# A mixer's side work reordered at the change of group, and attention's rope sum moved to GpSimd

**Trace summary.** The page is one execution under the profiler, slowest core; times in us unless marked ns, Lnnn a source line. Parts: engine busy times, 40 slices in busy tenths (PEclk is TensorE's granted clock), DMA queues, the critical chain, the costliest instruction groups (busy, mean ns, idle before and its releaser), DMA issues. The chain is left out here.

```text
span 2939.1 us, 38419 instructions
## 1 busy us (share of the span) xinstructions
PE 2610.5 (89%) x13604; PEld 2092.3 (71%) x13604; DVE 2091.2 (71%) x3099; ACT 1738.0 (59%) x3419; POOL 849.2 (29%) x574
## 2 busy tenths in 40 slices
PE   3599999999999899999999996499879999999984
PEld 1477777777777777777787775388658888888863
DVE  2187687778777777777777776444378888889866
ACT  3387586676676767767766763898343434433333
POOL 1244343334344344344333432200230111110002
PEclk8799999999999999999999998699989999999996
DMA  1442443342433434334334321433010000000001
GB/s 50 130 128 87 114 126 99 110 133 83 122 124 93 130 102 107 115 106 117 109 102 124 109 84 47 125 116 87 22 41 37 37 37 36 37 37 1 19 0 47
DMA packets 176893, 244.61 MB, mean 83 GB/s; under 512 B 54968, under 2 KB 122688, under 8 KB 166336
## 3 DMA queue, kind: packets, MB, share of 16 engines
q1 hardware_dynamic: 176704, 242.15, 27.2%
HBM read 236.86 MB, written 5.25 MB: 82 GB/s over the span
## 5 line engine op out<-in xcount | busy, mean ns | idle before, releaser
L866 POOL TENSOR_TENSOR in_wl<-ring,in_wh 128x512 fp32r<-128x512 f32 x288 | 402.7, 1401 | 816.8 <-ACT in_wh L752 816.8
L112 PE MATMUL mb<-xh,in_wh 128*128 128x512 f32 x1152 | 485.0, 421 | 94.9 <-POOL in_wl L866 94.9
L916 DVE SCALAR_TENSOR_TENSOR tmp<-mb,cw,tmp 128x511 f32<-128x511 f32 (+2 forms) x480 | 357.5, 748 | 191.4 <-ACT tmp L806 179.4
L114 PE MATMUL mb<-xh,in_wl 128*128 128x512 f32 x1152 | 466.1, 405 | 0.0
L113 PE MATMUL mb<-xl,in_wh 128*128 128x512 f32 x1152 | 463.9, 403 | 0.0
L112 PEld LDWEIGHTS mb<-xh,in_wh 128*128 128x128 f32 x1152 | 223.2, 194 | 162.3 <-ACT sgT L743 64.7
L769 ACT ACTIVATE mix<-mix,msmall 128x128 f32<-128x128 f32 x1024 | 307.3, 393 | 16.4 <-DMA mix<-decay_rows 16.4
L1653 ACT ACTIVATE sc<-sc,nb 128x256 f32<-128x256 f32 (+1 forms) x256 | 120.8, 474 | 243.9 <-DVE nb L1532 243.9
L114 PEld LDWEIGHTS mb<-xh,in_wl 128*128 128x128 f32 x1152 | 223.0, 194 | 54.9
L806 ACT ACTIVATE tmp<-mb,cw 128x512 f32<-128x512 f32 x160 | 124.9, 780 | 230.4 <-PE mb L114 230.4
L113 PEld LDWEIGHTS mb<-xl,in_wh 128*128 128x128 f32 x1152 | 224.0, 194 | 44.6
(11 more groups left out here) (206 smaller groups left out, 6114.7 us busy)
## 6 DMA issues: line engine op xcount, KB each, us to landing
ring<-in_w_in SPq DMA_DIRECT2D x288, 256.0 KB, 4.1
mix<-decay_rows SPq DMA_DIRECT2D x64, 1024.0 KB, 5.5
tmp<-exp_rows SPq DMA_DIRECT2D x96, 256.0 KB, 4.1
wraw<-in_w_out SPq DMA_DIRECT2D x64, 256.0 KB, 4.4
q<-in_codes SPq DMA_DIRECT2D x14, 768.0 KB, 6.5
am<-in_scales SPq DMA_DIRECT2D x28, 384.0 KB, 5.0
wqkv<-in_w_qkv SPq DMA_DIRECT2D x8, 1280.0 KB, 6.2
wo<-in_w_o SPq DMA_DIRECT2D x8, 1024.0 KB, 4.8
```

The costliest lines, as they stand in the source:

```text
L112: pe.matmul(out, lh, rh, start=start, stop=False)
L114: return pe.matmul(out, ll, rh, start=False, stop=stop)
L866: pool.tensor_tensor(wl[:, it % 2, :], ring[:, it % RING, :], plain(wh[:, it % 2, :]), ALU.subtract).then_inc(w_low, 1)
L916: ins = dve.scalar_tensor_tensor(out=tmp[:, n % TMP, a:], in0=step_bank[n % 4][:, 0:512 - a], scalar=cw[:, n, TAPS - 1 - a:TAPS - a], in1= ...
```

**Old kernel.**

- time, median of 3: 2943.86 us (2940.36 to 2944.8)
- profiled execution, its own time: 2940.8 us
- its span: 2939.1 us
- PE busy: 2610.5 us (89%)
- DVE busy: 2091.2 us (71%)
- ACT busy: 1738.0 us (59%)
- POOL busy: 849.2 us (29%), 574 instructions
- POOL rest parts of the mixer's items (L866): 402.7 us, 288 of 1401 ns
- ACT clips of the decays (L769): 307.3 us, 1024 of 393 ns
- ACT skip scalings (L758): 90.0 us, 128 of 715 ns
- DVE last sum of each rope (L1517): 56.1 us, 80 of 701 ns

**Computes.**

```python
# mixer: H=128 heads of P=64 channels, N=128 states, G=8 groups, chunks of 128 tokens
proj = einsum('bsd,ed->bse', x, in_proj_w)
gate, hBC, dt = split(proj)
hBC = silu(causal_conv_of_4_taps(hBC) + conv_b)
hs, Bm, Cm = split(hBC)
dt = clip(softplus(dt + dt_bias), 0, 100)
L = exp(segsum(dt * A))
Y_diag = einsum('bzlhn,bzshn,bhzls,bzshp->bzlhp', Cc, Bc, L, hs * dt)
Y_off  = einsum('bzlhn,bzhpn,bhzl->bzlhp', Cc, prev_states, exp(A_cum))
Y = Y_diag + Y_off + hs * D                  # D: one factor a head, the "skip"
g = Y * silu(gate)
g = g * rsqrt(mean(g * g, over a group) + 1e-5)
out = einsum('bsi,oi->bso', g * norm_w, out_proj_w)

# attention: 32 query heads, 8 key heads, head size 128, window of 128 tokens
q, k, v = x @ wq, x @ wk, x @ wv
q = concat(q1*cos - q2*sin, q1*sin + q2*cos)   # rope; k likewise
attn = softmax(where(in_window, q k^T / sqrt(128), neg))
out = (attn v) @ wo
```

**Patch.** In the mixer: the skip factors are loaded as one contiguous row a partition (every second one is used, shifted by one for the lower half of the partitions); the skip scaling goes from ScalarE to GpSimd; at the change of group the next weight item is issued before the small loads, and the loads of output weights 6 and 7 after them; in the first chunk ScalarE makes the high part of gate item 2 before the output weights and the clips, and GpSimd its rest part before the decayed values; the rest part of the gated output (`rest`) of chunks 0 to 2 is made a chunk later on VectorE; splitting of output weights 6 and 7 moves on VectorE from chunk 0 to chunk 1, and TensorE waits for the output weights tile by tile. In attention: the last sum of each rope goes from VectorE to GpSimd, whose list is now written step by step.

```diff
-        skip = sb("skip", [P, 2, GT])
+        skip = sb("skip", [P, 2, GH])
...
                 for n in range(2):
-                    sp.dma_start(skip[n * HP:(n + 1) * HP, g % 2, :],
-                                 dr["skip"][g].rearrange("(t s) -> s t", s=2)[n].unsqueeze(0)
-                                 .broadcast_to([HP, GT]), allow_slow_non_contiguous=True).then_inc(skip_in[g % 2], 16)
+                    sp.dma_start(skip[n * HP:(n + 1) * HP, g % 2, 0:GH - n],
+                                 dr["skip"][g, n:GH].unsqueeze(0).broadcast_to([HP, GH - n])).then_inc(skip_in[g % 2], 16)
...
                     rows_of(q + (c + 2) // BT_, (c + 2) % BT_)
-                    if q % B == 0 and c == 0:
-                        out_weights(q // B, 6)
-                        out_weights(q // B, 7)
-                    if c == 1 and q + 1 < Q:
-                        small_of(q + 1)
-                        if q % B == B - 1:
-                            group_of(q // B + 1)
                     if c < last_chunk:
                         item(gate_item(q + 1, 2 * c + 4))
+                        if c == 1 and q + 1 < Q:
+                            if q % B == B - 1:
+                                group_of(q // B + 1)
+                            small_of(q + 1)
+                        if q % B == 0 and c == 0:
+                            out_weights(q // B, 6)
+                            out_weights(q // B, 7)
...
# TensorE, finish
-                pe.wait_ge(wo_low, GT * (q // B + 1))
...
                 for t in range(GT):
+                    if c == 0 and q % B == 0:
+                        pe.wait_ge(wo_low, GT * (q // B) + t + 1)
...
# ScalarE
-            def skip_of(q, j):
...
-                act.activation(uT[:, j, :], uT[:, j, :], ACT.Copy,
-                               scale=skip[:, q // B % 2, j:j + 1]).then_inc(skipped, 1)
...
-                    if 4 <= n < CT:
-                        skip_of(q, n - 4)
...
-                if q % B == 0:
-                    out_high(q // B, 4)
-                    out_high(q // B, 5)
                 for c in range(BT_):
                     if c == 0:
                         gate_out(q + 1, 0)
-                        skip_of(q, GT - 2)
-                        skip_of(q, GT - 1)
+                        high_part(gate_item(q + 1, 2))
+                    if c == 0 and q % B == 0:
+                        out_high(q // B, 4)
+                        out_high(q // B, 5)
                     clipped(q + (c + 1) // BT_, (c + 1) % BT_)
-                    high_part(gate_item(q + 1, 2 * c + 2))
+                    if c:
+                        high_part(gate_item(q + 1, 2 * c + 2))
...
# GpSimd
+            def skip_of(q, j):
+                m = j + 2
+                pool.wait_ge(hs_turned, hs_s * q + m)
+                pool.tensor_scalar(uT[:, j, :], uT[:, j, :], skip[:, q // B % 2, 2 * j:2 * j + 1], None, ALU.mult).then_inc(skipped, 1)
...
+                    if n >= 4:
+                        skip_of(q, n - 4)
+                low_part(gate_item(q + 1, 2))
                 pool.wait_ge(small_in[q % 2], 64 * (q // 2) + 64)
                 decayed(q, 0)
+                skip_of(q, GT - 2)
+                skip_of(q, GT - 1)
                 for c in range(BT_):
...
-                    low_part(gate_item(q + 1, 2 * c + 2))
+                    if c:
+                        low_part(gate_item(q + 1, 2 * c + 2))
...
# VectorE
+            def rest(q, c):
+                dve.wait_ge(u_high, BT_ * q + c + 1)
+                dve.tensor_tensor(ul[:, :, :], uT[:, :, chunk(c)], plain(uh[:, :, :]), ALU.subtract).then_inc(u_low, 1)
...
                     if c:
+                        rest(q, c - 1)
                         square_tree(q, c - 1)
+                        if q % B == 0 and c == 1:
+                            out_low(q // B, 6)
+                            out_low(q // B, 7)
...
-                    if q % B == 0 and c == 0:
-                        out_low(q // B, 6)
-                        out_low(q // B, 7)
                     if c:
                         add(q, c - 1)
-                    dve.wait_ge(u_high, n + 1)
-                    dve.tensor_tensor(ul[:, :, :], uT[:, :, cs], plain(uh[:, :, :]), ALU.subtract).then_inc(u_low, 1)
+                    if c == last_chunk:
+                        rest(q, c)
...
# attention, VectorE, rope
                 dve.wait_ge(proj, r + 1)
+                if r >= 2:
+                    dve.wait_ge(roped, r - 1)
...
-                dve.wait_ge(cosd, r + 1)
-                dve.wait_ge(sind, 2 * (r + 1))
-                dve.tensor_tensor(qk[:, h, b * S:(b + 1) * S], ra[:, r % 2, :], rb[:, r % 2, :],
-                                  ALU.add).then_inc(roped, 1)
...
# attention, GpSimd
+            def turned_sum(u, h):
...
+                pool.wait_ge(cosd, r + 1)
+                pool.wait_ge(sind, 2 * (r + 1))
+                if u >= B:
+                    pool.wait_ge(sc_mm, BT_ * (u - 1))
+                pool.tensor_tensor(qk[:, h, b * S:(b + 1) * S], ra[:, r % 2, :], rb[:, r % 2, :],
+                                   ALU.add).then_inc(roped, 1)
...
+            for h in range(OWN):
+                turned_sum(0, h)
+            for s in range(-1, STEPS):
+                j, t = s // NT, s % NT
+                u, items = ahead_items(s)
+                if s >= 0 and t == 0:
+                    own_low(j + 1, 0)
+                if s >= 0 and t == 1:
+                    own_low(j + 1, 1)
+                    own_low(j + 1, 2)
+                if s >= 0 and t == 2:
+                    out_rest(j)
+                    own_low(j + 1, 3)
+                    own_low(j + 1, 4)
+                for n in items:
+                    if n < OWN:
+                        turned_sum(u, n)
```

More of the change, by code:

```diff
@@ L752, in high_part @@
                 act.activation(wh[:, it % 2, :], ring[:, it % RING, :], ACT.Copy).then_inc(w_high, 1)
-            def skip_of(q, j):
-                m = j + 2
-                act.wait_ge(hs_turned, hs_s * q + m)
-                act.activation(uT[:, j, :], uT[:, j, :], ACT.Copy,
-                               scale=skip[:, q // B % 2, j:j + 1]).then_inc(skipped, 1)
             def clipped(q, c):
@@ L797, in _ @@
                 act.wait_ge(cw_in, 32 * (q // B + 1))
-                act.wait_ge(skip_in[q // B % 2], 32 * (q // B // 2) + 32)
                 for n in range(CT + 1):
@@ L891, in _ @@
                         inverse_root(q - 1, last_chunk)
+                    if n == 3:
+                        pool.wait_ge(skip_in[q // B % 2], 32 * (q // B // 2) + 32)
+                    if n >= 4:
+                        skip_of(q, n - 4)
+                low_part(gate_item(q + 1, 2))
                 pool.wait_ge(small_in[q % 2], 64 * (q // 2) + 64)
                 decayed(q, 0)
+                skip_of(q, GT - 2)
+                skip_of(q, GT - 1)
                 for c in range(BT_):
@@ L1508, in rope @@
                     return
-                r, src, b = OWN * u + h, bank_of(u, h), u % B
+                r, src = OWN * u + h, bank_of(u, h)
                 dve.wait_ge(proj, r + 1)
+                if r >= 2:
+                    dve.wait_ge(roped, r - 1)
                 dve.tensor_tensor(ra[:, r % 2, :], src[:, :], cos[:, :], ALU.mult).then_inc(cosd, 1)
@@ L1606, in own_low, with out_rest @@
                                    ALU.subtract).then_inc(w_low, 1)
[L1608 to L1612, removed]
+            def turned_sum(u, h):
+                if u >= HALVES:
+                    return
+                r, b = OWN * u + h, u % B
+                pool.wait_ge(cosd, r + 1)
[4 more added lines that the diff above has]
+                                   ALU.add).then_inc(roped, 1)
+            def out_rest(j):
                 for h in range(QG):
@@ L1616, in _ @@
                                        ALU.subtract).then_inc(wo_low, 1)
-                for h in range(3, OWN):
-                    own_low(j + 1, h)
+            for h in range(OWN):
+                own_low(0, h)
+            for h in range(OWN):
+                turned_sum(0, h)
[14 more added lines that the diff above has]
+                        turned_sum(u, n)
         @block.scalar
```

**After the run.** The edit saved 3.0% of the run time.

The changed kernel took 2855.7 us (median of 4 runs, 2849.46 to 2860.03), the kernel before 2944.21 us (2940.36 to 2944.8): a ratio of 0.970, 95% interval 0.9681 to 0.972, 88.5 us less. The forecast was 2889 us, with a range of 2855 to 2925.

What follows compares the result with a forecast made beforehand. The prediction took the mixer as bound by TensorE with short gaps, and TensorE as always busy in attention. Gross gain 80 us less 25 gave 2944 - 55 = 2889 us, range 2855 to 2925 in 8 cases of 10.

Steps and rivals of the forecast that it cites:

- The start: Mixer's start, where weights only arrive: some 45 of the 94.9 us TensorE waits for GpSimd's rest parts, out of reach.
- putting the high part first: Mixer, first half of a group: closes TensorE's 4.56 us gap, with skips given to GpSimd; 4.6 us, seven times.
- the item first and the skip row contiguous: Mixer, second half of a group: weight item no longer behind small loads; about 3 us (3.1 in the sum), seven times.
- VectorE's rest part behind the scaling: Mixer, diagonal matmuls: moving the rest part takes some 10 us off TensorE's 34.0 us wait for VectorE's scaling.
- The clock: Mixer, changes of group: TensorE ran slowly after the gap, granted clock 0.78 over 12 us; about 15 us to gain.
- Attention: TensorE busy 200.00 of 200 us, VectorE 171.45; taking the rope sums from VectorE buys 5 us at most.
- GpSimd's 208 further operations and new waits: GpSimd, which also makes rest parts, gets about 208 more operations, and new waits appear behind closed ones; 25 us off.
- The rival: Mixer: GpSimd's skips delay its rest parts and slow VectorE, about 90 us, ending near 2955 us; slower was given 0.07.
- The terms named, 54, 15, 10 and 5: Gains in us: changes of group 54, clock 15, VectorE's rest part 10, attention 5 at most.
- 80 gross: Whole kernel: gain forecast before the 25 us taken off for GpSimd's added operations and new waits.
- The deduction of 25 us: Whole kernel: taken off the gross 80 us for GpSimd's about 208 more operations and new waits behind closed ones.

**Why the prediction was right in direction and too small.**

The main cause of the gain is that at the change of group three things that reached TensorE late, in part hidden behind one another, are now nearly on time: the weight item that the load of the skip row held up, the high part of gate item 2, and VectorE's scaling. TensorE's waits for weights fell from 94.9 to 33.7 us and those for the scaling from 34.0 to 6.8, while two others grew by 24.6 us together; its busy time fell by 23.4 us through the clock, with the same instructions. The parts do not add up one by one. With the high part first alone the kernel took 2962.4 us, slower than the 2944 before; with VectorE's rest part later alone 2919.4; with both 2927.3; with both and the skip row loaded contiguously 2888.9. The skip row was not tried without the two orders. Taken out of the changed kernel (2855.7 us), the high part's place costs 36 us and the rest part's 60.

Point by point:

- The start was put at 45 us of the 94.9 us of waits for weights, which left about 50 us in reach: slightly mis-sized. The start held 39.7 us before, and 33.7 us of it are left, so that 61.2 us went.
- At the first half of a group, putting the high part first was to close a gap of 4.56 us, seven times: this step failed. The gaps themselves were sized well (33.2 us in eight first halves). But the step took a gap as a sum that is paid back where it stands. With that order alone the gap did close, but the diagonal matmuls one step later stood 5.84 us for VectorE, their waits over the span rose from 34.0 to 87.1 us, and the kernel lost 18.5 us. In the group looked at, the next step came forward by only 1.3 us, and its 32 matmuls, at the lower clock behind the new stop, took 3.68 us where they had taken 1.97. With the rest part later as well, some 5 us still stood there in each of the eight first halves (40.2 us), and the contiguous skip row left them (40.5 us). They fell to 30.7 us with two rest parts of output weights behind the scaling, to 12.1 us in the changed kernel with the skips on ScalarE, and to none of 1 us or more with the skips on GpSimd, where a wait of 1.3 us for the state copy came instead. Only with the other parts is the order worth 36 us.
- At the second half, the item first and the skip row contiguous were to bring 3 us each, some 22 us: right mechanism, mis-sized and not divided. The contiguous row alone brought 38.5 us on top of both orders; the order of the loads is worth 6 us inside the changed kernel, with intervals that overlap. The row's 38.5 us are 30.5 us of waits for weights and 15.7 us of busy time through the clock, less waits that grew. In the kernel before, the waits for weights at second halves were 14.0 us in five stops of 1 us or more; with both orders they were 23.5 us in six, so part of what the row gave back had been opened by the orders. ScalarE's stop for the load fell from 10.23 to 1.12 us, and VectorE's wait for the exponential from 107.5 to 41.0 us, but TensorE's wait for the scaling stayed at 49 us.
- VectorE's rest part behind the scaling was to take 10 us off the 34.0: mis-sized. The wait fell by 27.2 us; alone the part is worth 24.5 us, and inside the changed kernel 60. There the rest part ahead of the scaling stops TensorE at both halves of nearly every group, 15 times for 2.9 us or more, where in the kernel before it was seven second halves at 2.4 us; 15.9 us of the 60 are busy time, through the clock.
- The clock was to give some 15 us: it gave 23.4 us of busy time. At the old gap the granted clock was 0.78 in a window of 12 us, and is 1.00 now; over 90 to 1740 us, which is nearly the whole mixer, it is 0.99 where it was 0.98.
- Attention was to give 5 us at most: it gave 0.8 us. In 200 us of it TensorE was busy for 200 before and after. VectorE handed over sums of 56.1 us and was busy only 7.6 us less, since its normalising instructions rose from 71.0 to 112.9 us in total.
- GpSimd's 208 further operations and new waits were to cost 25 us: such waits came, 18.2 us for the state copy behind the skips and 12.2 for the square sums. But with the skips back on ScalarE the kernel took 2854.8 us, the same, so moving them was no gain and no loss.
- The rival, in which GpSimd's skips cost 90 us, did not come. VectorE did stand 63.3 us for them, but TensorE only 18.2.

The terms named, 54, 15, 10 and 5, add up to 84 us; the prediction wrote 80 gross, near the 88.5 us measured. That is partly luck: a term that by itself was a loss (the high part's place) stood beside terms too small (the skip row, the rest part). The deduction of 25 us was the larger error in the total, and it put the measured time at the lower end of the range. New waits of that size did come, but the waits that fell were larger by as much (88.4 us, where the terms for them named 54 and 10).

Open is how the last 25 us divide, between the kernel with both orders, skip row and output rests (2879.5 us) and the changed kernel with ScalarE's skips (2854.8 us). The traces place 18.4 us of it at the first halves, where ScalarE made its last skips behind a wait of 2.12 us for a load and now makes them ahead of it, with 0.74 us left; no run has that place alone.

**What to carry to other kernels.**

Where engines work through fixed lists, the wait named at a gap is only the last one to end. Before summing the gaps, look in the same stretch at what each of the other engines would deliver next; if another is as late, the gap moves and little is gained, or time is lost, as here with the high part first alone. A tiny load cut into hundreds of single elements is not tiny for what stands behind it in the queue; look for it among the packets under 512 bytes and in the time a load takes to land. The DMA share did not give it away: in the kernel with both orders it was 0.26, at 54 GB/s, in the 12 us after the single elements were issued. And in a list, what TensorE waits for goes first: a rest part needed half a chunk later belongs behind a scaling needed now.

**What the runs showed of the hardware.**

- GpSimd and VectorE slow each other. In the changed kernel with the rest part early again, VectorE's rest part of 128x1024 took 1.21 us at its shortest and 2.92 beside GpSimd's state product, which took 3.40 us where its shortest was 1.91. The rest part, begun at 490.27 us, ended 1.08 us after the product (492.11). The Trainium skill, page "SBUF — State Buffer", section "SBUF: two separate sides", says that the two share a port pair, which one of them holds for a whole instruction; the trace agrees with that, in that the later one ended about its own length after the earlier. In attention the changed kernel shows the other side of it, here VectorE's normalising and GpSimd's rope sum in one step without and one with an overlap:

```profile
2382.84 1.14 DVE L1549 TENSOR_SCALAR sc<-sc,rc 128x256 f32<-128x256 f32 x4
...
2399.39 2.03 DVE L1549 TENSOR_SCALAR sc<-sc,rc 128x256 f32<-128x256 f32 x4
```

```profile
2399.19 1.29 POOL L1625 TENSOR_TENSOR qk<-ra,rb 128x512 f32<-128x512 f32 x1 [7.83 <-DVE rb L1526]
```

  The four normalising instructions start 0.20 us after the rope sum and take 0.89 us longer than the four without it.

- A scaling by one factor a partition is slow on GpSimd: 128x512 took 1.57 us (median of 128), on ScalarE 0.715, and GpSimd's own subtraction of two inputs of that size only 1.30 (median). The Trainium skill, "GPSIMD Engine Reference", section "Engine selection", calls operations with one input roughly line-rate there; here the one with one input took longer than the one with two.

- Number of packets, not bytes, made the skip row dear: 512 packets of one element landed in 10.8 us, 64 packets of one row in 3.8 us with both orders and the contiguous row, while the ring's 256 KB take 4.1 us. The Trainium skill, "DMA: Bandwidth & Descriptors", section "Specifications", puts the smallest transfer for full rate at 512 bytes; both forms of the row lie far below it (its packets of one row carry at most 64 bytes), and the traces show the difference between them all the same.
